# Four conditional residual layers: another order of loads and splitting, six waiting tiles, and another form of the pair with two matrices

### What does this kernel compute?

```python
# x: 32 batches x 64 rows x 1024 features, fp32; every layer picks its adapter or matrix by a per-batch id
x = x + (x @ W0.T + bias0 + scale[id0] * (x @ A0[id0].T) @ B0[id0].T)   # 8 adapters, rank 16
x = x + (x @ W1.T + bias1 + (x @ A1[id1].T) @ B1[id1].T)                # 32 adapters, rank 16
x = x + x @ W2[id2].T                                                   # 8 matrices, 1024 x 1024
x = x + einsum('bct,bcd->bdt', x, W3[id3])                              # 16 matrices, 64 x 64, over the rows
```

### What does the change do?

- Six places for waiting tiles instead of four; `b0_stage` and `b1_stage` share their columns, and `b1_split` moves into `side`.
- SyncE issues x and the adapter's A rows of pair j+2 in step j (before, of pair j+1), B rows, layer-3 matrices and stores in a new order, and layer-2 tiles last.
- The first matrix is split tile by tile behind the last product that reads W1, six tiles ahead of the last eviction of M.
- In the loop, the B rows of pair j+1 are split behind or ahead of the second matrix's tiles by case, the first half of a new matrix is split ahead of `b_again_parts`, and the second half is spread otherwise among the splits of x.
- A pair with two matrices stores xs2 by batch, so that a left operand of 128 columns holds hi and lo rows of one batch. One batch then takes 2 x 2 products per tile instead of 3 x 2 for the pair and 3 x 2 for its half; the hi and lo rows are added after it (ScalarE copies one, VectorE adds the other). The first batch goes to `y_ps`, the second to `y2_ps`.

```diff
-            def step(j, before=1, last=False):
-                if not last:
-                    sp.wait_ge(x_lo_ready, 2 * j + 2)
-                    load_x(j + 1)
-                    which = loras(j + 1)
-                    sp.wait_ge(a_lo_ready, j + 1)
-                    load_a(which)
...
-                    load_b(which)
...
-                    load_w3(j + 1)
...
-                    with sp.If(following != 0):
-                        first_chunks(rank + mixed + 2)
-                    store(j - 2)
...
-                    with sp.If(mixed != 0):
-                        other_chunks(rank + 1)
-                        first_chunks(rank + 2)
-                    with sp.If(following != 0):
-                        other_chunks(rank + mixed + 1)
+            def step(j):
+                b_rows(j + 1)
+                store(j - 2)
+                layer3_of(j + 1)
+                x_and_a(j + 2)
+                after_next(j - 2)
+                behind_layer2(j - 1)
...
@@ ScalarE
+            def behind_layer2(j, second, its_second, last=False):
+                following = next_of(act, j)
+                with act.If(second != 0):
+                    convert_second(second, j, FIRST_HALF)
+                with act.Else():
+                    if not last:
+                        b_hi_parts(j + 2)
+                xs2_hi(j + 1, 0, its_second)
+                with act.If(second != 0):
+                    convert_second(second, j, SECOND_HALF)
+                    act.wait_ge(stored, 32 * j + 16)
+                    copy_first(j)
+                    if not last:
+                        b_hi_parts(j + 2)
+                with act.Else():
+                    act.sem_inc(first_copied, 1)
+                    act.sem_inc(first_taken, 1)
                 with act.If(following != 0):
                     act.wait_ge(half_used, j + 1)
-                    convert(rank + mixed + 1, FIRST_HALF)
+                    convert(following, FIRST_HALF)
...
             def step(j, last=False):
+                before, second, its_second = next_of(act, j - 2), second_of(act, j - 1), second_of(act, j)
                 take_out(j - 2)
-                xs2_hi(j - 1, 1)
-                second_half_of_next(j - 2, SECOND_HALF[:1])
+                xs2_hi(j - 1, 1, second)
+                second_half_of(before, j - 2, SECOND_HALF[:1])
                 if not last:
                     a_hi(j + 1)
                 split_w3(j)
-                second_half_of_next(j - 2, SECOND_HALF[1:])
+                second_half_of(before, j - 2, SECOND_HALF[1:2])
                 if not last:
-                    for h in range(2):
-                        x_hi(j + 1, h)
+                    x_hi(j + 1, 0)
+                second_half_of(before, j - 2, SECOND_HALF[2:])
+                if not last:
+                    x_hi(j + 1, 1)
                 x2_hi(j)
...
@@ ScalarE, ahead of the loop
             take_m(6)
+            convert_first(range(6))
             take_m(7)
...
@@ TensorE, a pair with two matrices
+                def batch_half(to, h, batch, tiles=False, between=None):
+                    for k in (FIRST_HALF, SECOND_HALF)[h]:
+                        if not tiles:
+                            pe.wait_ge(w_lo, second * KT + (k + 1))
...
+                        for part_w in range(2):
+                            for cols in BANKS:
+                                op = nc.tensor.matmul(to[:, cols], xs2_batches[:, k, batch].rearrange("p s r -> p (s r)"), ring[:, k, part_w, cols],
...
+                with pe.If(second != 0):
+                    pe.wait_ge(x2_ready, PAIRS if last else i + 2)
+                    pe.wait_ge(xs2_lo_ready, 2 * i + 1)
+                    pe.wait_ge(w_lo, rank * KT + HK)
+                    batch_half(y_ps, 0, 1, tiles=True)
+                    between(0)
...
+                    batch_half(y_ps, 1, 1, tiles=True)
...
+                    batch_half(y2_ps, 0, 0)
...
+                        batch_half(y2_ps, 1, 0, between=between)
```

More of the change, by code:

```diff
@@ L39 @@
 STAGES = 4
+WAITING = 6
 SLOTS = BATCHES + 2
@@ L47, with place, landed @@
 T_FACTS = T_USED + MATS2 + 1
-T_MIXED, T_FOLLOWING = (T_FACTS + n * PAIRS for n in range(2))
-T_ALL = T_FOLLOWING + PAIRS
+T_SECOND, T_NEXT = (T_FACTS + n * PAIRS for n in range(2))
+T_ALL = T_NEXT + PAIRS
 SLOT_OF = (1, 0)
 WARM_UPS = 11
-LANDED = 16 * KT // STAGES
+def place(k):
+    return k % WAITING
+def landed(k):
+    return 16 * len(range(place(k), KT, WAITING))
 MASK_STEPS = 5
@@ L275, in load_chunk @@
             def load_chunk(matrix, rank, k):
-                if not (isinstance(rank, int) and rank == 0 and k < STAGES):
-                    sp.wait_ge(w_lo, rank * KT + (k - STAGES + 1))
-                sp.dma_start(w_stage[:, k % STAGES, :], wt[matrix, k]).then_inc(w_in[k % STAGES], 16)
+                if k >= WAITING:
+                    sp.wait_ge(w_lo, rank * KT + (k - WAITING + 1))
+                elif not (isinstance(rank, int) and rank == 0):
+                    sp.wait_ge(w_lo, (rank - 1) * KT + (max(range(k, KT, WAITING)) + 1))
+                sp.dma_start(w_stage[:, place(k), :], wt[matrix, k]).then_inc(w_in[place(k)], 16)
             def first_chunks(rank):
@@ L282, in first_chunks @@
                 with sp.If(used != 0):
-                    for k in range(STAGES):
+                    for k in range(WAITING):
                         load_chunk(used, rank, k)
@@ L287, in other_chunks @@
                 used = entry(sp, rank + T_USED, MATS2)
-                for k in range(STAGES, KT):
+                for k in range(WAITING, KT):
                     load_chunk(used, rank, k)
@@ L381, in _, with x_and_a @@
[L381 to L389, removed]
+            def x_and_a(j):
+                sp.wait_ge(x_lo_ready, 2 * j)
+                load_x(j)
+                which = loras(j)
+                sp.wait_ge(a_lo_ready, j)
+                load_a(which)
@@ new lines, in b_rows, with layer3_of, behind_layer2 @@
+            def b_rows(j):
+                which = loras(j)
+                sp.wait_ge(b_lo, 2 * j)
+                sp.wait_ge(b_again, 2 * j)
+                load_b(which)
+            def layer3_of(j):
+                sp.wait_ge(w3_lo_ready, j)
+                load_w3(j)
+            def behind_layer2(j):
+                second, following = second_of(sp, j), next_of(sp, j)
+                with sp.If(second != 0):
+                    other_chunks(second)
+                    first_chunks(second + 1)
+                with sp.If(following != 0):
+                    other_chunks(following)
@@ new lines, in after_next @@
+            def after_next(j):
+                following = next_of(sp, j)
+                with sp.If(following != 0):
+                    first_chunks(following + 1)
+            def step(j):
[5 more added lines that the diff above has]
+                behind_layer2(j - 1)
+            x_and_a(1)
+            other_chunks(0)
+            b_rows(1)
+            layer3_of(1)
+            x_and_a(2)
@@ L390, in _ @@
+            first_chunks(1)
+            b_rows(2)
+            layer3_of(2)
+            x_and_a(3)
+            behind_layer2(0)
+            with sp.Fori(2, PAIRS - 2) as j:
+                step(j)
+            b_rows(PAIRS - 1)
+            store(PAIRS - 4)
+            layer3_of(PAIRS - 1)
+            after_next(PAIRS - 4)
+            behind_layer2(PAIRS - 3)
+            store(PAIRS - 3)
+            after_next(PAIRS - 3)
+            behind_layer2(PAIRS - 2)
             store(PAIRS - 2)
-            rank, mixed = first_rank(sp, PAIRS - 1), mixed_of(sp, PAIRS - 1)
@@ L392, in _ @@
-            with sp.If(mixed != 0):
-                other_chunks(rank + 1)
+            after_next(PAIRS - 2)
+            second = second_of(sp, PAIRS - 1)
+            with sp.If(second != 0):
+                other_chunks(second)
             batches = of_pair(T_BATCH, BATCHES - 2, BATCHES - 1)
@@ L442, in _ @@
                 fold_w3(j + 1)
-                rank, mixed, following = first_rank(pool, j), mixed_of(pool, j), following_of(pool, j)
-                with pool.If(mixed != 0):
-                    fold(rank + 1, range(KT))
+                second, following = second_of(pool, j), next_of(pool, j)
+                with pool.If(second != 0):
+                    fold(second, range(KT))
                 with pool.If(following != 0):
[L447 to L450, removed]
+                    fold(following, range(KT))
+            second = second_of(pool, PAIRS - 1)
+            with pool.If(second != 0):
+                fold(second, range(KT))
         def x_of(h):
@@ L537, in b_hi_parts @@
                 act.wait_ge(b_in, 128 * j + 128)
-                nc.scalar.copy(b0_split[group(0, HI), :], b0_stage[group(0, HI), :]).then_inc(b_hi, 1)
-                nc.scalar.copy(b1_split[group(1, HI), :], b1_stage[group(1, HI), 0:FEATS]).then_inc(b_hi, 1)
```

(130 more changed lines are left out.)

276 lines of the change are left out of this document (129 added, 147 removed).

### What did one profiled run look like?

One profiled execution on the slowest core, in us unless ns is written; L12 is line 12 of the kernel. 1 busy time (PEld: TensorE's weight loads), 2 busy tenths in 40 slices (PEclk: granted clock), 3 DMA queues, 4 the chain that ended last, 5 costly groups with the idle time before them and its releaser, 6 DMA issues.

```text
span 621.0 us, 11131 instructions
## 1 busy us (share of the span) xinstructions
PE 587.2 (95%) x2742; PEld 485.2 (78%) x2743; DVE 327.2 (53%) x579; ACT 278.9 (45%) x369; POOL 58.6 (9%) x87
## 2 busy tenths in 40 slices
PE   8999999999998998699999869999995998999997
PEld 7888878888777886588888658888884885888885
DVE  6993220041796566555554774455667475555420
ACT  5632211042586283536346463635465545272412
POOL 3340001000031001000300200002010102000000
PEclk9999999999999999799999989999999999999999
DMA  8756723010053224513121552213143425031102
GB/s 318 227 167 70 86 83 138 18 52 17 5 202 137 75 72 168 202 37 97 40 68 36 194 166 82 74 33 100 36 169 106 167 57 165 19 93 44 35 1 68
DMA packets 66013, 60.92 MB, mean 98 GB/s; under 512 B 42050, under 2 KB 50242, under 8 KB 65988
## 3 DMA queue, kind: packets, MB, share of 16 engines
q1 hardware_dynamic: 65988, 60.63, 33.3%
HBM read 49.33 MB, written 11.27 MB: 98 GB/s over the span
## 4 chain that ended last, share of the span: by engine, by line
PE 76%; DVE 7%; issue 6%; SPq 3%; ACT 3%; DMA 2%; DVEq 1%; ACTq 1%; POOL 0%; POOLq 0%
PE y_ps L1172 22%; PE y_ps L1130 21%; PE y_ps L1082 11%; PE t_ps L1082 5%; PE t_ps L1161 5%; DVE ring L887 3%; PE y_ps L1063 2%; PE low_ps L1120 2%; SPq L225 1%; PE y_ps L1059 1%; PE low_ps L1063 1%; PE t_ps L1063 1%; DVE ops L905 1%; DMA a_stage<-a_tab 1%; PE y_ps L1188 1%
## 5 line engine op out<-in xcount | busy, mean ns | idle before, releaser
L1172 PE MATMUL y_ps<-ring,ops 128*128 128x512 f32 (+1 forms) x792 | 191.5, 395 | 5.9 <-issue 3.3
L1130 PE MATMUL y_ps<-wm,ops 128*128 128x512 f32 x768 | 180.0, 391 | 0.0
L1172 PEld LDWEIGHTS y_ps<-ring,ops 128*128 128x128 f32 (+1 forms) x792 | 146.3, 188 | 40.1 <-issue 4.8
L1130 PEld LDWEIGHTS y_ps<-wm,ops 128*128 128x128 f32 x768 | 141.9, 188 | 29.0 <-DVE arena L894 0.2
L887 DVE TENSOR_TENSOR ring<-arena,ring 128x1024 fp32r<-128x1024 f32 x40 | 48.1, 1250 | 24.3 <-ACT ring L551 19.1
L1082 PE MATMUL y_ps<-ring,wm 128*128 128x512 f32 x240 | 55.3, 390 | 0.0
L1161 PE MATMUL t_ps<-w_split,ops 128*128 128x256 f32 x256 | 38.2, 295 | 17.1 <-DVE ops L905 14.8
L1161 PEld LDWEIGHTS t_ps<-w_split,ops 128*128 128x128 f32 x256 | 36.4, 201 | 21.1 <-DVE ops L905 16.1
L524 ACT CAST ops<-arena 128x512 fp32r<-128x512 f32 x32 | 19.4, 622 | 73.3 <-PE y_ps L1130 73.3
L1082 PEld LDWEIGHTS y_ps<-ring,wm 128*128 128x128 f32 x240 | 44.9, 188 | 9.3
L432 POOL TENSOR_TENSOR arena<-arena,ident 128x128 f32<-128x128 f32 x40 | 28.0, 710 | 232.5 <-DMA arena<-wt 228.7
(11 more groups left out here) (144 smaller groups left out, 604.6 us busy)
## 6 DMA issues: line engine op xcount, KB each, us to landing
arena<-wt SPq DMA_DIRECT2D x48, 512.0 KB, 4.6
arena<-xt SPq DMA_DIRECT2D x32, 256.0 KB, 2.8
out<-arena SPq DMA_DIRECT2D x30, 256.0 KB, 3.1
arena<-w SPq DMA_DIRECT2D x8, 576.0 KB, 5.2
a_stage<-a_tab SPq DMA_DIRECT2D x64, 64.0 KB, 1.9
arena<-b_tab SPq DMA_DIRECT2D x64, 64.0 KB, 2.0
arena<-a_cols SPq DMA_DIRECT2D x8, 256.0 KB, 4.1
a_tab<-bias SPq DMA_DIRECT2D x4, 256.0 KB, 8.5
```

Source lines behind the costliest of these rows:

```text
L1130: op = nc.tensor.matmul(y_ps[:, cols], xs[:, k, part_x, :], wm[:, k, part_w, cols], start=k == 0 and part_x == part_w, stop=False)
L1172: op = nc.tensor.matmul(y[0:m, cols], xs2[:, k, part_x, 0:m], ring[:, k, part_w, cols], start=k == 0 and part_x == part_w, stop=k == KT - ...
```

### What were the times without the change?

| | before |
|---|---|
| median of 3 runs | 625.91 us |
| profiled execution | 622.85 us, span 621.0 us |
| TensorE matmul busy | 587.2 us (95%) |
| VectorE / ScalarE busy | 327.2 us (53%) / 278.9 us (45%) |
| GpSimd busy | 58.6 us (9%) |
| chain that ended last | TensorE 76%, VectorE 7%, issue 6%, ScalarE 3%, DMA 2% |
| layer-2 products (L1172) | 792 matmuls, 191.5 us |
| splitting of layer-2 tiles | ScalarE L551 x40, 1048 ns each; VectorE L887 x40, 1250 ns each |
| mean TensorE clock granted | 0.988 |

### Faster or slower?

New time over old: 0.9469, so faster.

| | before | after |
|---|---|---|
| median | 625.54 us (4 runs, 622.2 to 628.33) | 592.0 us (4 runs, 590.74 to 594.11) |
| ratio to before | | 0.9469, 95% interval 0.9415 to 0.9524 |
| profiled execution, span | 622.85 us, 621.0 us | 594.11 us, 592.3 us |
| TensorE matmul busy | 587.2 us (95%) | 575.4 us (97%) |
| TensorE weight load busy | 485.2 us (78%) | 480.1 us (81%) |

The spans differ by 28.7 us, the medians by 33.5; the profiled execution of before was one of its shorter ones, that of after the longest of its four.

What follows compares the result with a forecast made beforehand. TensorE was taken to bound the loop over pairs, leaving gains mainly where the matrix changes. Gains of about 25 (changes), 8 (pair with two matrices) and 3 (start) sum to 36 us off 625.9: predicted 590 us, range 581 to 602.

Steps and rivals of the forecast that it cites:

- The changes of matrix: Three steps where a whole pair changes its layer-2 matrix: 1 to 2 us left of each wait, gain about 25.
- the loads for the lead: At matrix changes: earlier x and adapter rows, six tiles landed ahead and tiles before B rows remove ScalarE's 7.88 us wait.
- The pair with two matrices: Its step: 48 extra products become 16, saving 7.3 us; transfer wait goes, 1.6 us wait for x2 comes; net gain 8.
- The start: Start of kernel: six tiles split under the last weight product, where about 4.4 us were lost; gain 3 us.
- The way to a slower kernel: Loop: branches and tight transpose-to-eviction path stall TensorE 3 us in each of 16 pairs, 638 us; slower by over 1%: 0.02.

Runs made afterwards that it cites:

- the best version built on the kernel before: Kernel before with first four tiles ahead of the B-row copies, x between the tiles and the plan read once: 604.0 us, ratio 0.9674.

### Why was the prediction right in its total, and where it was wrong?

**The size.** 590 us was forecast, with 581 to 602, and 592.0 us measured, 33.5 us less than before, of which the two profiled executions show 28.7. That it came out so near is partly luck: two terms missed in opposite ways, by 4.6 and by 11.5 us, and the gain of the two profiled executions is 7.3 us short of the 36 forecast.

**The changes of matrix, about 25 us expected: 29.6 measured.** The main cause of the gain is that TensorE no longer stands in the three steps in which a whole pair takes another layer-2 matrix. They had taken 35.9, 35.4 and 35.5 us, and each takes the pace of 25.75 us now. The forecast left 1 to 2 us of each; nothing was left.

**What brought it, read wrong in part.** The prediction took the loads for the lead: ScalarE had stood 7.88 us for adapter rows that were issued behind the matrix tiles. It named the earlier splitting ahead of the B rows only as a third help. With four places again and x and the adapter rows again behind the tiles, the changed kernel took 596.0 us and lost only 4.2 us in the three changes, so 25.4 of the 29.6 us stay without them; most of it comes from the lists of ScalarE and VectorE. Two things in these lists work together. One is that the first four tiles of the new matrix are split ahead of 4.2 us of copies of B rows. With that place put back behind the copies besides, the changed kernel took 610.2 us and lost 19.0 us in the three changes. The other is that the plan, the table that says which matrix comes next, is no longer read three times in front of the tiles. In the kernel before, three reads stood in front of every group of tiles of a next matrix in the lists of ScalarE and VectorE, about 0.5 us each on VectorE. With the first four tiles moved ahead of the copies alone, the kernel before took 620.1 us and its changes cost 24.0 us; with the plan besides read once at the head of a step it took 605.3 us and they cost 8.7. That is 20.9 of the 29.6 us without any change of the loads.

Two paths lead from these lists to TensorE. On the longer one, splitting the first tiles frees their places, then the other four tiles are issued, behind them x and the adapter rows, and behind their landing come the splits, x2 and the transposes. With the first tiles moved alone, VectorE began them 2.1 us earlier in the first change, and the loads came 2.1 us and the transposes 2.3 us earlier. In the kernel before the tail was a wait of 4.9 us on TensorE, after which it ran at a granted clock of 0.55. The shorter path has no load in it, and the prediction did not name it: VectorE's splits for the adapter products stand behind the tiles in its list, and TensorE waited 4.0 us for them in the three changes before. With the first tiles moved alone this went to 0, while the wait for the transposes stayed (14.8 us before, 14.4 us then); with the plan read once too, that fell to 7.4 us.

**Four places and the order of loads.** They hide what is left: with four places alone the changed kernel lost 3.0 us in the three changes (598.6 us, one run), with x and the adapter rows alone behind the tiles nothing (588.4 us, one run), with both 4.2. Moving x between tiles 5 and 6 was worth 1.3 us in all three changes without the single reads, and 0.8 us with them, within what the steps of one run differ by.

**The pair with two matrices, a gain of 8 us expected: a loss of 3.5.** This is the step that failed. The count was right: 64 products instead of 96, 7.3 us less for TensorE, and 1.50 us of waiting for x2, where 1.6 had been put. Wrong was that the wait for the second matrix's tiles, 2.60 us in the kernel before, would go. A shorter first batch makes the second matrix needed sooner, and its tiles came no sooner. ScalarE stood 6.9 us in front of reading the transposes, which it may do only once TensorE is through the first half of the second batch, with tile 4 next in its list; and SyncE issued tiles 6 and 7 behind x and the adapter rows. TensorE waited 3.81, 0.47 and 1.09 us, ran behind the first of these at a granted clock of 0.50, and waited 1.76 us more in the next step. With x and the adapter rows issued behind the tiles the kernel took 588.4 us in one run, and the pair with two matrices cost 5.9 us less than in the changed kernel. So the new order of loads, meant for the changes, was itself a loss with these inputs. With tiles 4 and 5 also split ahead of the transposes, the wait of 3.81 us was gone and one of 2.90 us for tile 6 had taken its place (587.4 us).

**The start, 3 us expected: 2.6 measured** between the first products of pair 0 and pair 2. No run took the early splitting of the first matrix apart from the rest. With four tiles split there instead of six, and four places, this stretch took 44.3 us in one run, and 43.2 us with x and the adapter rows also behind the tiles, against 42.8 in the changed kernel and 45.4 before.

**The way to a slower kernel** that was named, added branches that stall every pair by 3 us, did not occur: the ordinary step takes 25.75 us before and after.

**Left open:** how the rest of the gain divides between the changed kernel's single-entry plan and the place of stores and layer-3 matrices in SyncE's list; the best version built on the kernel before still lost 7.9 us in the three changes, against 4.2 of the changed kernel with its loads put back.

### What carries over to other kernels?

When a transfer lands late, follow it back to what let it be issued: here the adapter rows were late because a tile split was late, and that was late because of copies and reads of a table in the splitting engine's list. Look too at what stands behind the late work in the same list: here the splits for the adapter products, with no load between. Work that frees a buffer goes first in a list, and run-time decisions are read at the head of a step, where the engine has slack. When a change shortens the work ahead of a wait, look where the data for the next work comes from before counting the saving; each of two causes that stand behind one another shows its worth only when the other is gone.

### What did the runs show of the hardware that was not expected?

- Reading an entry of a table in SBUF into a register took about 0.5 us on VectorE's sequencer (0.31 and 0.18 in the chain). On SyncE six such reads stood between the last tile and the adapter rows: in the kernel before, tiles ended being issued at 346.64, x was issued at 348.65 and the adapter rows at 352.28, and in the chain the reads fill about 4.0 of these 5.6 us. The profile counts none of it as busy time of an engine; only the chain of waits shows it.
- A wait can cost more than its length. In the kernel before, the 4.80 us without a matmul between 362.50 and 367.30 were followed by this stretch (windows; columns as above):

```profile
367.30:371.00 3.70, 3.68 (x13) 3.28 (x14) 2.82 (x4) 2.04 (x4) 0.00 (x0) 0.55 1.02 297
```

- There eight transposes took 1.83 us instead of 1.12 and 18 products 5.30 instead of 4.27, 1.7 us in all. Behind the wait of 2.58 us, in the kernel before with the first tiles moved and the plan read once, nothing of the kind was lost.
- Of the 28.7 us between the two spans, 16.9 were time without a matmul and 11.8 matmul busy time; 32 products less account for 7.3 of these, and slow matmuls count as busy. The Trainium skill, page "Trainium Kernel Development and Optimization", section "Performance Expectations", calls matmul busy time a bad metric for how near a kernel is to its roofline, and names the busy share of the weight loads as one of two good ones; here that went from 78% to 81%, the matmul share from 95% to 97%, for a span 4.6% shorter.
